# Post-norm attention and FP4 feed-forward block on one core: closing part, prologue order, a third slot for turned p, gate banks, x order in short tiles and score groups

### Which function is being tuned?

```python
# y: (8, 2048, 256); Wq, Wk, Wv, Wo: (256, 256); w_gate, w_up: (704, 256); w_down: (256, 704); all float32
def attn(y):
    q, k, v = (y @ Wq + bq) / 16, y @ Wk + bk, y @ Wv + bv
    scores = where(causal, einsum('bqd,bkd->bqk', q, k), -inf)
    return einsum('bqk,bkd->bqd', softmax(scores), v) @ Wo + bo

def fp4(x):                                   # blocks of 16 along the last dim
    scale = max(max(abs(block)) / 6, 1e-12)
    return GRID[searchsorted(MID, abs(block / scale))] * sign(block) * scale   # GRID 0 .5 1 1.5 2 3 4 6

def ffn(x):
    h = silu(fp4(x) @ fp4(w_gate).T) * (fp4(x) @ fp4(w_up).T)
    return fp4(h) @ fp4(w_down).T

x = layernorm(y + attn(y))
out = layernorm(x + ffn(x))
```

### Which lines change?

- Closing part: the seven draining steps give way to a written-out sequence on every engine. The last exponential is followed at once by the turning of its p; the four remaining gate and up products follow each other; x of the last two tiles and h of the last tile are quantised by VectorE instead of GpSimd; the last 64 rows of the turned h are no longer moved by a transfer but multiplied as a block of their own, against zeros.
- Prologue: the gate weights are loaded first, the up weights ahead of Wv and Wo; VectorE begins the second quantisation before it waits for the combined Wq Wk'.
- pT has three slots, and group 2 of p is turned, copied and split before the last score group, its maximum and the exponential of the next tile.
- In tiles whose scores take at most two groups, gate takes banks 2 and 3 and up banks 0 and 1.
- In tiles of one score group ScalarE and VectorE treat the x of tile t-2 before the turned h.
- Tiles 4, 8 and 12 of a batch put their scores 128 columns further, so that the groups are of 384 and 256 columns at the ends instead of 512 and 128, where the ring of keys allows it (13 tiles).
- TensorE drops several waits, and others are placed before the last product of the group ahead (`ahead`).

```diff
 V_SLOTS = TILES + 1
+P_SLOTS = 3
 V_COLS = H + 2
 QSCALE = 1.0 / 16.0
...
         probs = sb("probs", [P, 2, SEQ])
         late = sb("late", [P, 6, H])
         yb, xq, c2 = late[:, 0:2, :], late[:, 2:4, :], late[:, 4:6, :]
...
-        def gate_bank(a):
-            return score_bank(a)
-
-        def up_bank(a):
-            return score_bank(2 + a)
-
-        def both_halves(which):
-
+        def upper_gate(tile):
+
+            return 0 <= tile < LAST - 3 and (tile + 3) % TILES // CHUNK < 2
+
+        def gate_bank(tile, a):
+            return score_bank(a + (2 if upper_gate(tile) else 0))
+
+        def up_bank(tile, a):
+            return score_bank(a + (0 if upper_gate(tile) else 2))
+
+        def both_halves(tile, which):
+
+            which = 1 - which if upper_gate(tile) else which
             return psS[:, :].rearrange("p (w a n) -> p w a n", a=2, w=2)[:, which, :, 0:HALF]
 
...
-        def h_bank(a):
-
-            return (psA[:, :], slice(0, ROWS)) if a == 0 else (psB[:, 0:KD * P - ROWS], slice(ROWS, KD * P))
+        def h_bank(tile, a):
+
+            first, second = (psA, psB) if tile != LAST - 1 else (score_bank(0), score_bank(1))
+            return (first[:, :], slice(0, ROWS)) if a == 0 else (second[:, 0:KD * P - ROWS], slice(ROWS, KD * P))
...
+        def moved(t):
+
+            on, i = turns(t)
+            ends = [(on * TILES + c * CHUNK - 1) % (RING * CHUNK) for c in range(1, groups(i))]
+            return P if i % CHUNK == 0 and i > 0 and RING * CHUNK - 1 not in ends else 0
+
+        def score_cols(t, c):
+
+            lead = moved(t)
+            return max(c * ROWS, lead), min((c + 1) * ROWS, lead + (t % TILES + 1) * P)
...
             gu = blocks(raw_gu, H)
             full, rest = divmod(INNER, P)
-            sp.dma_start(blocks(raw_q, H), Wq.rearrange("(k p) n -> p k n", p=P)).then_inc(qk_loaded, 16)
-            sp.dma_start(blocks(raw_k, H), Wk.rearrange("(k p) n -> p k n", p=P)).then_inc(qk_loaded, 16)
             sp.dma_start(gu[:, 0:full, :], wg[0:full * P, :].rearrange("(j p) n -> p j n", p=P)).then_inc(first_loaded, 16)
             sp.dma_start(gu[0:rest, full, :], wg[full * P:INNER, :]).then_inc(first_loaded, 16)
             sp.dma_start(gu[rest:P, full, :], wu[0:P - rest, :]).then_inc(first_loaded, 16)
+            sp.dma_start(blocks(raw_q, H), Wq.rearrange("(k p) n -> p k n", p=P)).then_inc(qk_loaded, 16)
+            sp.dma_start(blocks(raw_k, H), Wk.rearrange("(k p) n -> p k n", p=P)).then_inc(qk_loaded, 16)
+            sp.dma_start(gu[:, full + 1:FFN_TILES, :],
+                         wu[P - rest:INNER, :].rearrange("(j p) n -> p j n", p=P)).then_inc(second_loaded, 16)
+            load(0, 0)
             sp.dma_start(blocks(raw_v, H), Wv.rearrange("(k p) n -> p k n", p=P)).then_inc(vo_loaded, 16)
             sp.dma_start(blocks(raw_o, H), Wo.rearrange("(k p) n -> p k n", p=P)).then_inc(vo_loaded, 16)
-            load(0, 0)
-            sp.dma_start(gu[:, full + 1:FFN_TILES, :],
-                         wu[P - rest:INNER, :].rearrange("(j p) n -> p j n", p=P)).then_inc(second_loaded, 16)
...
-
-                    wait(sp, x2_done, t - LAG + 1)
-                    sp.dma_start(out_v[t - LAG], x2[:, (t - LAG) % 2, :]).then_inc(stored[(t - LAG) % 2], 16)
+                    store(t - LAG)
...
+            def close():
+
+                def power(col, tile, count):
+                    pool.wait_ge(var_set, count)
+                    dst = rstd1(tile) if col == 0 else rstd2(tile)
+                    pool.tensor_tensor(dst, ve[:, col:col + 1], minus_half[:, 0:1], ALU.pow).then_inc(rstd_set, 1)
+
+                hv_divided(pool, LAST - 3)
+                hv_added(pool, LAST - 3)
+                hp_rounded(pool, LAST - 3)
+                power(0, LAST, LAST + 1)
+                hq_scaled(pool, LAST - 3)
...
+            for t in range(LAST + 1):
+                step(0, t)
+            close()
...
-            size_of_w(FIRST)
+            size_of_w(SECOND)
             act.wait_ge(turned_w, 2)
             act.activation(raw_vT, psS[:, 2 * ROWS:2 * ROWS + KH * H], ACT.Copy).then_inc(attn_w_act, 1)
...
-            size_of_w(SECOND)
+            for n in range(FIRST_BANKS):
+                copy_w(n)
             act.wait_ge(attn_w, A_QBIAS)
             copy_work(0, *first_work[2])
-            for n in range(FIRST_BANKS):
-                copy_w(n)
+            size_of_w(DOWN)
             copy_work(0, *first_work[3])
-            size_of_w(DOWN)
             for n in range(FIRST_BANKS, len(w_banks)):
                 copy_w(n)
...
+                work = chunk_work(t, LAST + 1)
+                if has(1) and i > 0:
+                    copy_p(t - 1, 2)
                 if has(0):
 
-                    wait(act, max_done, after_tile(it, t, more=1))
+                    act.wait_ge(max_done, after_tile(it, t, more=1))
                     wait(act, turned_p, after_group(it, t - 1, 0))
-                    act.activation(probs[:, t % 2, 0:(i + 1) * P], psS[:, 0:(i + 1) * P], ACT.Exp,
+                    act.activation(probs[:, t % 2, 0:(i + 1) * P], psS[:, moved(t):moved(t) + (i + 1) * P], ACT.Exp,
                                    bias=exp_bias[:, t % 2:t % 2 + 1],
                                    accum_out=row_sum[:, t % 2:t % 2 + 1]).then_inc(exp_done, 1)
-                copy_p(2)
-                copy_p(3)
-                early = not has(0) or groups(i) == 1
+                if has(1):
+                    if i == 0:
+                        copy_p(t - 1, 2)
+                    copy_p(t - 1, 3)
+                if t == LAST:
+                    return
+                early = groups(i) == 1
                 if early:
+                    if has(2):
+                        size_of_x(t - 2)
...
+            w_times_inv(SECOND)
+            w_rounded(FIRST)
             dve.wait_ge(made, 1)
             dve.tensor_copy(qbias[:, :], psS[:, 3 * ROWS:3 * ROWS + KH]).then_inc(attn_w, 1)
...
-            w_rounded(FIRST)
-            dve.wait_ge(second_loaded, 16)
-            w_times_inv(SECOND)
             rest_of_work(0, *first_work[0])
+            w_rounded(SECOND)
             dve.wait_ge(attn_w_act, B_VO_HI)
             dve.tensor_tensor(wvo_lo[:, :, 0:H], blocks(psS[:, ROWS:ROWS + KH * H], H),
                               wvo_hi[:, :, 0:H].bitcast(F32), ALU.subtract).then_inc(attn_w, 1)
             dve.wait_ge(made, 2)
             dve.tensor_copy(vbias[:, :], psS[:, 2 * ROWS:2 * ROWS + H]).then_inc(attn_w, 1)
             rest_of_work(0, *first_work[1])
-            w_rounded(SECOND)
-            rest_of_work(0, *first_work[2])
             dve.wait_ge(down_loaded, 16)
             w_times_inv(DOWN)
             for n in range(FIRST_BANKS):
                 w_rest(n)
+            rest_of_work(0, *first_work[2])
+            w_rounded(DOWN)
             rest_of_work(0, *first_work[3])
-            w_rounded(DOWN)
             for n in range(FIRST_BANKS, len(w_banks)):
                 w_rest(n)
...
                     else:
                         for c in range(groups(i)):
-                            wait(dve, scores_done, after_group(it, t, c + 1))
-                            lo, hi = c * ROWS, min((c + 1) * ROWS, (i + 1) * P)
+                            if c == groups(i) - 1:
+                                rest_of_p(t - 1, 2)
+                            dve.wait_ge(scores_done, after_group(it, t, c + 1))
+                            lo, hi = score_cols(t, c)
                             dve.tensor_reduce(chunk_max[:, c:c + 1], psS[:, lo:hi], AX.X, ALU.max).then_inc(max_part, 1)
-                            if c == 0:
-                                h_magics()
+                            if c == 0 and has(4):
+                                h_magics(t - 4)
...
+                    moments2(t - 6, t - 1)
+                if has(1):
+                    if i == 0:
+                        rest_of_p(t - 1, 2)
+                    rest_of_p(t - 1, 3)
+                if groups(i) == 1 and has(2):
+                    x_magics(t - 2)
                 for item in work:
...
+                x_magics(LAST - 2)
+                residual1(LAST - 1)
+                rest_of_p(LAST, 0)
+                moments1(LAST - 1)
+                rest_of_p(LAST, 1)
+                x_maxima(LAST - 1)
+                x_inverse(LAST - 1)
+                xv_divided(dve, LAST - 1)
+                gated_product(LAST - 3)
+                rest_of_x(LAST - 2, psC)
+                h_maxima(LAST - 3)
+                rest_of_p(LAST, 2)
+                h_inverse(LAST - 3)
+                rest_of_p(LAST, 3)
+                quantised_x(LAST - 1)
+                h_magics(LAST - 3)
+                residual1(LAST)
+                moments1(LAST)
+                turned(LAST - 5)
+                x_maxima(LAST)
+                x_inverse(LAST)
+                xv_divided(dve, LAST)
...
+                gated_product(LAST)
```

(255 more changed lines are left out.)

591 lines of the change are left out of this document (353 added, 238 removed).

### Where does the old version spend its time?

One profiled execution on the slowest core, in us unless ns is written; L12 is line 12 of the kernel. 1 busy time (PEld: TensorE's weight loads), 2 busy tenths in 40 slices (PEclk: granted clock), 3 DMA queues, 4 the chain that ended last, 5 costly groups with the idle time before them and its releaser, 6 DMA issues.

```text
span 2120.2 us, 40089 instructions
## 1 busy us (share of the span) xinstructions
PE 2047.4 (97%) x14168; PEld 1925.6 (91%) x14168; DVE 1441.3 (68%) x3593; ACT 1373.2 (65%) x2770; POOL 1313.4 (62%) x1304
## 2 busy tenths in 40 slices
PE   5799999999999999999999999999999999999997
PEld 4699999999999998999989999999999999999986
DVE  6676667666776667776677666776667766776664
ACT  2576667765776667766587656766667765776553
POOL 0475558655686547765587555876468655676546
PEclk8899999999999999999999999999999999999998
DMA  2000000000000000000010000000000000000000
GB/s 81 12 21 22 12 22 26 26 22 9 26 26 22 23 22 26 22 17 22 19 30 22 14 21 22 27 25 22 12 22 26 26 22 9 26 26 22 12 12 24
DMA packets 59735, 47.80 MB, mean 23 GB/s; under 512 B 7633, under 2 KB 59282, under 8 KB 59538
## 3 DMA queue, kind: packets, MB, share of 16 engines
q1 hardware_dynamic: 58720, 45.25, 7.3%
q10 hardware_dynamic: 818, 0.00, 0.0%
HBM read 19.99 MB, written 16.78 MB: 17 GB/s over the span
## 4 chain that ended last, share of the span: by engine, by line
PE 80%; DVE 9%; ACT 6%; issue 3%; POOL 2%; DMA 0%; ACTq 0%; POOLq 0%; DVEq 0%; SPq 0%
PE psS L901 13%; PE psS L903 13%; PE psS L902 13%; PE psO L901 8%; PE psO L903 8%; PE psO L902 8%; PE psA L1047 3%; PE psA L1075 2%; PE psB L1047 2%; PE psC L901 2%; PE psC L902 1%; PE psC L903 1%; PE psS L1105 1%; DVE pT_lo L762 1%; ACT probs L609 1%
## 5 line engine op out<-in xcount | busy, mean ns | idle before, releaser
L609 ACT ACTIVATE probs<-psS,exp_bias 128x128 f32<-128x128 f32 (+15 forms) x128 | 149.7, 1170 | 369.3 <-DVE exp_bias L826 368.6
L901 PE MATMUL psS<-wgu_hi,xT_hi 128*128 128x352 f32 x1024 | 341.7, 334 | 5.1 <-ACT probs L609 4.5
L901 PE MATMUL psO<-v_hi,pT_hi 128*128 128x256 f32 x1088 | 323.2, 297 | 16.4 <-DVE pT_lo L762 16.4
L482 POOL TENSOR_TENSOR xv<-xv,xp 128x256 f32<-128x256 f32 x128 | 94.2, 736 | 382.6 <-DVE xp L779 382.6
L902 PE MATMUL psS<-wgu_lo,xT_hi 128*128 128x352 f32 x1024 | 330.9, 323 | 0.0
L903 PE MATMUL psS<-wgu_hi,xT_lo 128*128 128x352 f32 x1024 | 330.5, 323 | 0.0
L903 PE MATMUL psO<-v_hi,pT_lo 128*128 128x256 f32 x1088 | 307.3, 282 | 0.0
L902 PE MATMUL psO<-v_lo,pT_hi 128*128 128x256 f32 x1088 | 306.9, 282 | 0.0
L476 POOL TENSOR_TENSOR ffn<-ffn 128x704 f32<-128x704 f32 x128 | 217.8, 1701 | 126.9 <-DVE ffn L779 126.9
L454 POOL TENSOR_TENSOR ffn<-ffn,hinv 128x704 f32<-128x704 f32 x128 | 177.9, 1389 | 166.0 <-DVE hinv L883 163.5
L871 DVE TENSOR_TENSOR ffn<-ffn,psS 128x704 f32<-128x704 f32 x128 | 113.6, 888 | 203.2 <-PE psS L903 182.2
(11 more groups left out here) (173 smaller groups left out, 6201.2 us busy)
## 6 DMA issues: line engine op xcount, KB each, us to landing
y_in<-in_L_attn_y_all SPq DMA_DIRECT2D x32, 512.0 KB, 4.4
out<-x SPq DMA_DIRECT2D x128, 128.0 KB, 2.0
hT_x<-hT_hi SPq DMA_DIRECT2D x256, 32.0 KB, 1.9
nx<-in_L_ffn_w_down SPq DMA_DIRECT2D x1, 704.0 KB, 9.4
ffn<-in_L_ffn_w_gate SPq DMA_DIRECT2D x1, 640.0 KB, 6.1
ffn<-in_L_ffn_w_up SPq DMA_DIRECT2D x1, 640.0 KB, 8.3
probs<-in_L_attn_Wq SPq DMA_DIRECT2D x1, 256.0 KB, 3.5
probs<-in_L_attn_Wk SPq DMA_DIRECT2D x1, 256.0 KB, 4.6
```

The source lines that it names most:

```text
L482: pool.tensor_tensor(xv[:, :], xv[:, :], xp[:, :].bitcast(F32), ALU.add).then_inc(x_quant, 1)
L609: act.activation(probs[:, t % 2, 0:(i + 1) * P], psS[:, 0:(i + 1) * P], ACT.Exp, bias=exp_bias[:, t % 2:t % 2 + 1], accum_out=row_sum[:, t ...
L901: pe.matmul(dst, a_hi, b_hi, start=first, stop=False)
```

### How long did it take before?

| | before |
|---|---|
| time, median of 3 runs | 2119.72 us (2118.64 to 2121.2) |
| the profiled execution, its own time | 2121.97 us |
| its span | 2120.2 us |
| granted TensorE clock, mean | 0.989 |
| TensorE products busy | 2047.4 us (97%), 14168 instructions |
| VectorE busy | 1441.3 us (68%) |
| ScalarE busy | 1373.2 us (65%) |
| GpSimd busy | 1313.4 us (62%) |

### Did it help?

Change in run time: -2.2%.

| | before | after |
|---|---|---|
| time, median | 2119.68 us (4 runs) | 2072.22 us (4 runs, 2071.15 to 2073.52) |
| ratio, 95% interval | | 0.9776 [0.9759, 0.9793] |
| span of the profiled execution | 2120.2 us | 2069.3 us |
| prologue: start to the mask product of the first tile | 57.5 us | 49.6 us |
| body: from there to the mask product of the last tile | 1992.0 us | 1958.2 us |

The change makes the kernel 47.5 us faster. Of the 50.9 us by which the two profiled spans differ, 7.9 us lie in the prologue, 33.8 us in the body, 9.2 us in the closing part. (The parts add up to more than 47.5 us because the profiled execution before took 2121.97 us, more than its median, and that after 2071.15 us, less than its median.) The mask product ends the scores of each tile once, so it is a mark that both traces have.

What follows compares the result with a forecast made beforehand. The prediction took TensorE to bound the body. Its terms, 17 + 3 + 6 + 16 = 42 us, take 2119.7 to 2078 us, range 2064 to 2096.

Steps and rivals of the forecast that it cites:

- 17 us of waits: Body: 17 us taken of the 26.3 us TensorE waits for pT_lo, turned x and gate.
- 3 us of even score groups: Body, score products: 384 and 256 columns instead of 512 and 128 save about 0.2 us a tile, 13 tiles, 3 us.
- 6 us in the prologue: Prologue: gate weights first and second quantisation ahead of the wait for Wq Wk' fill some of VectorE's 17.6 us idle: 6 us.
- 16 us in the closing part: Closing part: four gate products early, VectorE quantising the last tiles, no transfer of the turned end: 16 us together.
- TensorE bounds the body: Body, 70 to 2050 us: TensorE busy 1951.5 of 1980 us at full granted clock, its waits there small.
- The reasons given for the waits for p and x: Body: products with v wait for pT_lo, 12.3 us; turning x waits for GpSimd, 9.5 us, 5.1 us of it once.
- that for the gate: Body: gate waits for the exponential, 4.5 us; gate in the upper banks goes at this.
- Dropping waits that were already met: Removed waits that were already met: counted as nothing.
- quantising by VectorE: Closing part: VectorE quantising the last tiles, one of three items in the 16 us.
- The danger named: Long tiles: group-2 copies before exponential and last maximum, 1.2 us uncovered in each of 56, 67 us, time 2165; slower 0.04.

### Why the forecast of 42 us less held in sum, while its body was too small and its closing part too large

The sum forecast was 17 us of waits and 3 us of even score groups in the body, 6 us in the prologue and 16 us in the closing part. In the profiles the body gave 33.8 us, the prologue 7.9 us and the closing part 9.2 us, so the total came near 42 us partly by luck: a body 14 us too small was in part made up by a closing part 7 us too large.

The main cause of the 47.5 us is that TensorE, which limits the body, loses far less to waits for x in short tiles and for group 2 of turned p in long ones. Putting x of short tiles back alone made the changed kernel 2087.1 us instead of 2072.2 us (body 15.3 us longer); putting group 2 of p back behind the exponential alone made it 2084.4 us (body 11.8 us longer). With the regrouped scores (3.1 us), the third slot (1.6 us, in the old order) and the gate banks (2.6 us) these are 34.4 us, against 33.8 us that the body lost. That the two agree so closely is chance: the last two are hardly more than the 1.6 us by which a body varies, and the parts act on each other. By the distances of starts from before to after, the products of p and v gained most, some 23 us, gate some 10 us and turned x some 9 us, and some 12 us of these were lost again at the down product and the scores.

- That TensorE bounds the body, and that only its waits and the small score groups can be won there, was right, though new waits at other products were not counted. Its products take the same distances in both traces (0.12 us for 256 columns, 0.16 us for 352).
- The waits that would go were taken as 17 us, out of 26.3 us that the profile lists for p, x and gate. By the list the waits did fall by 17 us, from some 29 to 12 us, but the body lost some 31 us beside the score groups. This step failed in its size, and the way of reading is at fault: the listed idle time of TensorE is too short. A product of 256 columns is recorded as 0.28 us long while the next one can start 0.12 us after it, so each listed wait is about 0.16 to 0.25 us too short, and a shorter one is not listed at all. Turning x lost 14.7 us in 29 places by the distances of the starts, where the list has 9.5 us in 8. The Trainium skill, page "Perfetto Trace Analysis", section "Per-instruction lifecycle: what the profiler-reported window actually captures", says that the end time of a TensorE instruction is estimated from its size, not observed. The trace agrees: products recorded as 0.28 us long start 0.12 us apart.
- The reasons given for the waits for p and x were right, that for the gate only in part. The place of group 2 ahead of the exponential carries the gain at p; with the old order, going from three slots to two cost only 3 us by the medians (2084.4 to 2087.3 us), within the spread. x put back behind the turned h costs most. Gate in the upper banks takes the wait for the exponential away, but with gate back in the lower banks the time was 2073.6 us, hardly changed, since the down product behind it waits less for its turned h then: of 5.2 us by which gate came later, 2.7 us were made good there. So about half of what the upper banks win at gate is lost one product later.
- Even score groups were taken as 0.2 us a tile and 3 us in 13 tiles. Measured by comparing tiles of the two traces: 0.24 us a tile, 3.1 us. No run took this part back alone.
- Dropping waits that were already met was counted as nothing. This was not tested as such. With the waits that the change had moved put back at the head of their groups the kernel took 2071.0 us, so at least their place does not matter.
- The prologue was taken as 6 us and gave 7.9 us. In the first 20 us VectorE works 12.85 us instead of 5.47 us: the weights come sooner and the second quantisation no longer stands behind the combined Wq Wk'. Which of the two gives how much was not tried. Some 1 us is the granted clock: the last 13 products up to the first mask product took 2.6 us at a clock of 0.50 before and 1.7 us at 0.87 after.
- The closing part was taken as 16 us and gave 9.2 us: the term was too large. From the last mask product to the end of the last up product it went from 49.0 to 36.9 us, 12.1 us less: TensorE was idle for 6.6 us of it before and for 0.9 us after, with a clock of 0.93 before and 1.00 after, now that the four gate and up products stand close together. The mark flatters this stretch, as one down product more stands behind it now (295 products before, 271 after). From there to the end it went from 21.7 to 24.6 us, 2.9 us more, with 65 products before and 91 after.
- In that last stretch the sum had counted quantising by VectorE as a gain. With the last h quantised by GpSimd again the kernel took 2073.5 us, hardly more. By the traces, what holds up the end is the order of the engines: the last h is ready 4.3 us before TensorE turns it, because the down product of the tile before, which waits 3.0 us for its own copy and split and then runs 1.4 us longer than at the full clock, stands ahead of it. The stretch in three pieces shows that this wait is the whole difference: from the last up product to the last h ready 10.7 us before and 10.3 us after, from there to its turning 0.1 and 4.3 us, from there to the end 10.9 and 10.0 us. No run turned the last h sooner, so what it would give is open, and so is what each other part of the closing part gives.
- The danger named, copies of group 2 that hold up the exponential by some 1.2 us in each of 56 long tiles, did not come. GpSimd, ScalarE and VectorE are 63 to 71% busy, but no run shows that this is the reason. What the new order costs is 0.1 to 0.2 us in each of tiles 9 to 12 of a batch: with group 2 put back behind the exponential these gained 4.5 us in all, while tiles 13 to 15 and the one behind them lost 15.4 us.

The windows of the closing part, of the kernel before (columns: PE, PEld, DVE, ACT, POOL busy, granted clock, DMA share, GB/s):

```profile
2049.50:2098.50 49.00, 42.45 (x295) 41.29 (x295) 26.69 (x63) 22.40 (x47) 29.52 (x28) 0.93 0.06 17
2098.50:2120.20 21.70, 10.86 (x65) 9.60 (x63) 7.84 (x18) 6.01 (x15) 9.69 (x9) 0.78 0.09 30
```

And up to the first mask product, before and after:

```profile
54.86:57.50 2.64, 2.64 (x13) 2.64 (x13) 0.37 (x1) 0.54 (x2) 0.00 (x0) 0.50 0.11 25
```

```profile
47.93:49.59 1.66, 1.66 (x13) 1.66 (x13) 0.05 (x1) 0.54 (x2) 0.00 (x0) 0.87 0.18 40
```

### What carries over to other kernels?

Where TensorE is the limit, price its waits by the distance of the starts at that place, less the distance at the same place where nothing is late, and not by the listed idle time; small waits that repeat in every tile are then seen too. Before a wait's removal is counted in full, look at what the next product on the same engine needs: if that comes from another chain, part of the gain turns into a wait there. What a part costs when it is put back is its worth in the changed kernel, and such costs need not add up to what the whole change won. In a closing part, sum the stretch ahead of the last long product and the chain behind it apart, and check in the trace that each queue holds the last tile's work as early as it is ready.

### What did the runs show of the hardware that was not expected?

A product of 128 columns starts 0.10 to 0.11 us after the one before it, hardly less than one of 256 columns (0.12 us), at the full granted clock; one of 384 takes 0.17 us and one of 512 takes 0.23 us. Whether a wait that is already met stands at the head of a group of products or before its last product made no difference that can be seen (2071.0 against 2072.2 us).
